# Low-rank mixture stage: a new order of TensorE's work and other PSUM banks for its outputs

### Which function is being tuned?

```python
logits = x @ Wg.T
probs = softmax(logits)
rw, sel = top_k(probs, 2)
rw = rw / rw.sum(-1)
base1, base3 = x @ W1.T, x @ W3.T             # 256 -> 896
a1_all = einsum('th,erh->ter', x, A1)         # 256 -> 8*32
a3_all = einsum('th,erh->ter', x, A3)
for k in range(2):
    mask = one_hot(sel[:, k], 8)
    x1 = base1 + einsum('ter,efr->tf', mask[..., None] * a1, B1)
    x3 = base3 + einsum('ter,efr->tf', mask[..., None] * a3, B3)
    x2 = silu(x1) * x3
    lora2 = einsum('ter,ehr->th', mask[..., None] * a2(x2), B2)
    out += (x2 @ W2.T + lora2) * rw[:, k]
x = x + out
```

### Which lines change?

All `w1`/`w3` products are split off as `base`; those of the feature tiles 0 and 1 are made ahead of the units. In half 0 the low products of both channel tiles stand ahead of the transposes of the routing rows; masks are spread ahead of the weights. In half 1 the base, mask, low and weight products are placed between and beside the down products of half 0, which are accumulated with a wait for each GpSimd sum. The banks are chosen by the tables `SELX`, `LOW`, `SEL` and `DOWN`. ScalarE copies masks ahead of weights; VectorE's first multiplication by the weights waits for their copies; counts of the semaphores follow.

```diff
+    DOWN = (4, 5), (2, 3)
+    SELX, LOW, SEL = [((0, 1), (6, 7)), ((2, 3), (6, 7))], [((4, 5), (2, 3)), ((6, 7), (4, 5))], [(6, 7), (2, 3)]
 # lora_vector, per half
-            e.wait_ge(*k["r_spread_out"].at(6 * h + 2 + 2 * c + 2))
+            e.wait_ge(*k["r_spread_out"].at(6 * h + 2 * c + 2))
+            if h:
+                e.wait_ge(*k["r_down"].at(2))
...
+            if x == 0:
+                e.wait_ge(*k["r_spread_out"].at(6 * h + 6))
 # lora_scalar: the two rwb copies now follow the four maskx copies
 # lora_tensor
-    for h in range(NH):
-        if h:
-            e.wait_ge(*k["r_product"].at(14))
-        (weights' spreads; per c: masks' spreads, low products)
-        e.wait_ge(*k["load_r"].at(112))
-        e.wait_ge(*k["r_low_masked"].at(8 * h + 8))
-        e.wait_ge(*k["r_spread_out"].at(6 * h + 6))
-        (units)
-        e.wait_ge(*k["r_y_sum"].at(7 * h + 7))
-        e.wait_ge(*k["r_low_sum"].at(2 * h + 2))
-        (down products, c = 0, 1, into banks 4 and 5)
+    def base(h, ft):
+        for j, w in enumerate((m.w1, m.w3)):
+            mm(e, banks[2 * (ft % 2) + j][:, :], [(w[:, c, tile(ft)], k.XC[:, c, half(h)]) for c in range(CT)], stop=False)
+    def down(h, c):
+        bank = banks[m.DOWN[h][c]][:, :]
+        for ft in range(FT):
+            e.wait_ge(*k["r_y_sum"].at(7 * h + ft + 1))
+            e.matmul(bank, m.w2[:, ft, tile(c)], m.ys[:, ft, :], start=ft == 0, stop=False, skip_group_check=True)
+        e.wait_ge(*k["r_low_sum"].at(2 * h + 2))
+        mm(e, bank, [(m.b2[:, x, tile(c)], m.u2[:, x, :]) for x in range(CT)], start=False).then_inc(k["r_down"].up(), 1)
+    low_products(0, 0)
+    low_products(0, 1)
     e.wait_ge(*k["r_hot"].at(2))
     rows_tensor(k, e, m.hot, 18, k["r_rows_turned"])
     e.wait_ge(*k["r_rows_ready"].at(1))
+    spread_masks(0, 0)
+    spread_masks(0, 1)
+    e.wait_ge(*k["load_r"].at(112))
+    e.wait_ge(*k["r_spread_out"].at(2))
+    base(0, 0)
+    e.wait_ge(*k["r_spread_out"].at(4))
+    spread_weights(0)
+    e.wait_ge(*k["r_low_masked"].at(8))
+    base(0, 1)
+    body(0)
+    e.wait_ge(*k["r_product"].at(14))
+    base(1, 0)
+    spread_masks(1, 0)
+    e.wait_ge(*k["r_low_sum"].at(2))
+    spread_masks(1, 1)
+    down(0, 0)
+    e.wait_ge(*k["r_spread_out"].at(10))
+    low_products(1, 0)
+    spread_weights(1)
+    down(0, 1)
+    e.wait_ge(*k["r_spread_out"].at(12))
+    base(1, 1)
+    e.wait_ge(*k["residual"].at(7))
+    low_products(1, 1)
+    e.wait_ge(*k["r_low_masked"].at(16))
+    body(1)
+    e.wait_ge(*k["r_product"].at(28))
+    for c in range(CT):
+        down(1, c)
```

More of the change, by code:

```diff
@@ L1680, in lora_vector @@
                     src = m.md[c][:, :] if i else m.maskx[:, 0, c, :]
-                    e.tensor_tensor(m.am[i][j][:, c, :], src, banks[4 + j][:, :], ALU.mult).then_inc(k["r_low_masked"].up(), 1)
+                    e.tensor_tensor(m.am[i][j][:, c, :], src, banks[m.LOW[h][c][j]][:, :], ALU.mult).then_inc(k["r_low_masked"].up(), 1)
         for x, (ft, i) in enumerate(units):
@@ L1706, in lora_vector @@
             e.wait_ge(*k["r_down"].at(2 * h + c + 1))
-            add_residual(k, e, h, c, banks[4 + c])
+            add_residual(k, e, h, c, banks[m.DOWN[h][c]])
 def lora_scalar(k, e):
@@ L1719, in lora_scalar @@
             e.wait_ge(*k["r_low_sum"].at(2))
-        for i in range(2):
-            e.wait_ge(*k["r_spread"].at(6 * h + i + 1))
-            e.copy(m.rwb[:, i, :], banks[i][:, :]).then_inc(k["r_spread_out"].up(), 1)
         for c in range(CT):
             for i in range(2):
-                e.wait_ge(*k["r_spread"].at(6 * h + 2 + 2 * c + i + 1))
-                e.copy(m.maskx[:, i, c, :], banks[2 + i][:, :]).then_inc(k["r_spread_out"].up(), 1)
+                e.wait_ge(*k["r_spread"].at(6 * h + 2 * c + i + 1))
+                e.copy(m.maskx[:, i, c, :], banks[m.SELX[h][c][i]][:, :]).then_inc(k["r_spread_out"].up(), 1)
+        for i in range(2):
+            e.wait_ge(*k["r_spread"].at(6 * h + 4 + i + 1))
+            e.copy(m.rwb[:, i, :], banks[m.SEL[h][i]][:, :]).then_inc(k["r_spread_out"].up(), 1)
         for x, (ft, i) in enumerate(units):
@@ L1752, in lora_tensor, with low_products, spread_masks @@
     token_logits_tensor(k, e, 3, m.wr, m.E, k["r_logits"])
+    e.wait_ge(*k["load_r_first"].at(64))
+    units = m.order()
+    at = {u: n for n, u in enumerate(units)}
+    def low_products(h, c):
+        for b, w in zip(m.LOW[h][c], (m.a1, m.a3)):
+            mm(e, banks[b][:, :], [(w[:, x, tile(c)], k.XC[:, x, half(h)]) for x in range(CT)]).then_inc(k["r_low"].up(), 1)
+    def spread_masks(h, c):
+        for i, b in enumerate(m.SELX[h][c]):
+            mm(e, banks[b][:, :], [(m.selx[:, i, c, :], m.rows[:, half(h)])]).then_inc(k["r_spread"].up(), 1)
@@ new lines, in spread_weights, with low @@
+    def spread_weights(h):
+        for i, b in enumerate(m.SEL[h]):
+            mm(e, banks[b][:, :], [(m.sel[:, i, :], m.rows[:, half(h)])]).then_inc(k["r_spread"].up(), 1)
+    def base(h, ft):
+        for j, w in enumerate((m.w1, m.w3)):
+            mm(e, banks[2 * (ft % 2) + j][:, :], [(w[:, c, tile(ft)], k.XC[:, c, half(h)]) for c in range(CT)], stop=False)
+    def low(h, ft, i):
+        e.wait_ge(*k["r_weighted"].at(14 * h + at[ft, i] + 1))
+        for c in range(CT):
+            last = e.matmul(banks[4 + 2 * i + c][:, :], m.a2[:, ft, tile(c)], m.y[i][ft % 3][:, :], start=ft == 0, stop=ft == FT - 1, skip_group_check=True)
+        last.then_inc(k["r_second"].up(), 1)
@@ new lines, in down, with body @@
+    def down(h, c):
[5 more added lines that the diff above has]
+        mm(e, bank, [(m.b2[:, x, tile(c)], m.u2[:, x, :]) for x in range(CT)], start=False).then_inc(k["r_down"].up(), 1)
+    def body(h):
+        for x, (ft, i) in enumerate(units):
+            b = 2 * (ft % 2)
+            if i == 0:
+                if ft >= 2:
+                    e.wait_ge(*k["r_product"].at(14 * h + at[ft - 2, 1] + 1))
+                if ft >= 2:
+                    base(h, ft)
+            else:
+                e.wait_ge(*k["r_product"].at(14 * h + at[ft, 0] + 1))
+            for j, lw in enumerate((m.b1, m.b3)):
+                last = mm(e, banks[b + j][:, :], [(lw[:, c, tile(ft)], m.am[i][j][:, c, :]) for c in range(CT)], start=False)
+            last.then_inc(k["r_up"].up(), 1)
+            if i == 1:
+                low(h, ft, 0)
+                if ft > 0:
+                    low(h, ft - 1, 1)
+        low(h, FT - 1, 1)
@@ L1755, in lora_tensor @@
     e.wait_ge(*k["r_rows_ready"].at(1))
-    e.wait_ge(*k["load_r_first"].at(64))
-    units = m.order()
-    at = {u: n for n, u in enumerate(units)}
-    for h in range(NH):
-        if h:
-            e.wait_ge(*k["r_product"].at(14))
[L1762 to L1774, removed]
-        e.wait_ge(*k["load_r"].at(112))
-        e.wait_ge(*k["r_low_masked"].at(8 * h + 8))
-        e.wait_ge(*k["r_spread_out"].at(6 * h + 6))
[L1779 to L1801, removed]
-        e.wait_ge(*k["r_y_sum"].at(7 * h + 7))
-        e.wait_ge(*k["r_low_sum"].at(2 * h + 2))
-        for c in range(CT):
-            mm(e, banks[4 + c][:, :], [(m.w2[:, ft, tile(c)], m.ys[:, ft, :]) for ft in range(FT)] +
-               [(m.b2[:, x, tile(c)], m.u2[:, x, :]) for x in range(CT)]).then_inc(k["r_down"].up(), 1)
```

### What did one profiled run look like?

One profiled execution on the slowest core, in us unless ns is written; L12 is line 12 of the kernel. 1 busy time (PEld: TensorE's weight loads), 2 busy tenths in 40 slices (PEclk: granted clock), 3 DMA queues, 4 the chain that ended last, 5 costly groups with the idle time before them and its releaser, 6 DMA issues. The chain is left out here.

```text
span 1920.9 us, 16324 instructions
## 1 busy us (share of the span) xinstructions
PE 1609.6 (84%) x5242; PEld 873.2 (45%) x5242; DVE 1241.3 (65%) x2009; ACT 910.7 (47%) x1615; POOL 335.5 (17%) x208
## 2 busy tenths in 40 slices
PE   5997788788879899867998989776678887799998
PEld 2564354376534344333444444333323332257776
DVE  7684574434336536538787877659679899855655
ACT  5544244433322112247787777724565543324443
POOL 1002232231001101100000000000027666412322
PEclk8997899876779999998998989876789898989999
DMA  2003762350120000010000010200100000011110
GB/s 74 1 1 99 265 225 98 70 91 1 34 100 0 0 0 0 1 59 25 25 16 32 14 33 1 76 18 1 46 0 1 0 1 1 5 68 56 47 56 22
DMA packets 40729, 79.81 MB, mean 42 GB/s; under 512 B 9058, under 2 KB 26420, under 8 KB 38342
## 3 DMA queue, kind: packets, MB, share of 16 engines
q1 hardware_dynamic: 35558, 53.08, 9.2%
q0 software_dynamic: 5088, 25.69, 3.9%
HBM read 70.49 MB, written 7.22 MB: 40 GB/s over the span
## 5 line engine op out<-in xcount | busy, mean ns | idle before, releaser
L2786 POOL TENSOR_TENSOR s_bu<-s_rep,s_du 128x1024 f32<-128x1024 f32 x64 | 150.8, 2357 | 697.8 <-ACT s_rep L2703 612.9
L2641 DVE TENSOR_TENSOR_SCAN s_bu<-bank,s_bu 128x1024 f32<-128x1024 f32 x64 | 145.9, 2280 | 14.1 <-ACT bank L2712 14.0
L2875 PE MATMUL bank<-s_bu,ident 128*128 128x512 f32 x256 | 132.8, 644 | 0.9 <-DVE s_dl L2588 0.2
L157 PE MATMUL bank<-e_xs,e_wsp 128*128 128x512 f32 x528 | 127.7, 391 | 0.7 <-issue 0.7
L2712 ACT ACTIVATE bank<-s_dl,s_an 128x510 f32<-128x510 f32 x128 | 82.8, 682 | 76.4 <-DVE s_bu L2641 76.3
L157 PE MATMUL bank<-r_am,r_b 128*128 128x512 f32 x240 | 109.8, 598 | 0.0
L157 PEld LDWEIGHTS bank<-e_xs,e_wsp 128*128 128x128 f32 x528 | 99.0, 188 | 22.8 <-issue 1.9
L157 PE MATMUL bank<-conditioned,g_wqk 128*128 128x512 f32 x160 | 88.2, 681 | 7.4 <-DVE g_wqk L1904 7.4
L1746 POOL TENSOR_TENSOR r_ys<-r_y,r_y 128x512 f32<-128x512 f32 x14 | 22.9, 1632 | 339.1 <-DVE r_y L1691 339.1
L1733 ACT ACTIVATE r_sl<-bank 128x512 f32<-128x512 f32 x28 | 16.7, 597 | 137.3 <-PE bank L157 134.2
L2657 DVE TENSOR_TENSOR s_bu<-s_bu,bank 128x1024 f32<-128x1024 f32 x64 | 76.5, 1195 | 7.4 <-PE bank L2806 7.4
(11 more groups left out here) (500 smaller groups left out, 3693.2 us busy)
## 6 DMA issues: line engine op xcount, KB each, us to landing
e_wgu<-in_e_gu SPq DMA_DIRECT2D x22, 256.0 KB, 2.7
b_vw<-b_values SPq DMA_DIRECT2D x48, 64.0 KB, 3.4
e_wd<-in_e_down SPq DMA_DIRECT2D x22, 128.0 KB, 2.6
r_w<-in_r_w SPq DMA_DIRECT2D x3, 896.0 KB, 8.0
g_wqk<-in_g_qk SPq DMA_DIRECT2D x4, 640.0 KB, 4.0
g_wgv<-in_g_gv SPq DMA_DIRECT2D x4, 640.0 KB, 4.0
g_wo<-in_g_wo SPq DMA_DIRECT2D x4, 512.0 KB, 3.5
m_sorted<-m_zero SPq DMA_DIRECT2D x1, 1920.0 KB, 13.2
```

Source lines behind the costliest of these rows:

```text
L157: last = e.matmul(out, lhs, rhs, start=start and n == 0, stop=stop and n == len(pairs) - 1, skip_group_check=True)
L2641: e.tensor_tensor_scan(b, flat(k.pairs[n % 2][:, :, :]), b, 0.0, ALU.mult, ALU.add).then_inc(k["s_scanned"].up(), 1)
L2786: e.tensor_tensor(m.bu[n % m.NBU][:, :, :], m.rep[:, 2 * np:2 * np + 2, :], m.du[:, et, half(h)].unsqueeze(1).to_broadcast([P, 2, HALF]), ...
L2875: summed = e.matmul(banks[6][:, :], k.ident[:, :], m.bu[(n - 1) % m.NBU][:, i, :], start=np == 0 and i == 0, stop=np == m.NP - 1 and i == ...
```

### How long did it take before?

| what | value |
| --- | --- |
| median of 3 runs | 1920.2 us (1915.66 to 1925.34) |
| the profiled execution | 1922.1 us, span 1920.9 us |
| PE busy over the span | 1609.6 us (84%) |
| VectorE (DVE) / ScalarE (ACT) / GpSimd (POOL) busy | 1241.3 / 910.7 / 335.5 us |
| 561 to 660 us (units of half 0): PE busy of 99 us, granted clock | 95.91 us, 0.97 |
| 668 to 686 us (down products of half 0): PE busy of 18 us, granted clock | 17.82 us, 0.83 |

### What did the forecast say?

The prediction took TensorE to bound the stage, busy 95.91 of 99 us in the units. Its terms, 13.5 + 9 + 6 - 3 = 25.5 us of gain, led to 1895 us, range 1886 to 1905.

### Did it help?

The edit saved 1.1% of the run time.

The changed kernel takes 1898.75 us (median of 4 runs, 1895.92 to 1900.15), the kernel before, run beside it, 1918.94 us (median of 4, 1915.66 to 1925.34). The ratio is 0.9889 with a 95% interval from 0.986 to 0.9918: faster by about 20 us. Forecast were 1895 us, within 1886 to 1905.

A forecast was written before the change was run, and what follows sets the result against it.

The forecast's parts named there:

- the start of half 0: Before half 0's units: low products in PE's wait, first tile's shared products beside the chain; gain 10 + 3.5 = 13.5 us.
- the router's wait: Start of half 0: PE waits 7.94 us for the router; 16 instructions of low products, 7 us, fit there.
- The chain of masks, copies and ten VectorE products: Start of half 0, after the routing rows at 540.6: what is left takes 2.6 + 6.8 us, until about 550.
- the first tile's shared products: Start of half 0: 8 instructions, 3.5 us, lie beside the chain of masks, copies and VectorE products.
- Between the halves: From last a2 product to half 1's units: 36.5 us instead of 38.5, including 7 us of shared products; gain 9 us.
- the slow start of the down products: Between the halves: 14 down products taking 9.17 against 6.17 us; this goes with the wait before it.
- The end: End of the stage: the 3.99 us wait and the slow start, 7.94 - 6.17, go; gain 6 us.
- The price in the units: Units of both halves: closer first units, with scans between them, make PE wait about 1.5 us in each half.
- The way to the other side: Half-clock low products (14 us) delay routing rows by 6 us, units stall; about 1932 us; chance of slower 0.02.
- The stall of the closer units: In the case for a slower kernel: the closer units stall on VectorE by 2 us each.

### Why was the prediction right, and where its sizes were off?

The gain is 20.2 us by the medians, 21.8 us in the stage of the trace; forecast were 25.5. The direction, the mechanism and the range hold; one term, the start of half 0, was 3.1 us too large, and another came out right because two errors cancelled.

**The main cause.** TensorE bounds this stage, and the change puts its work into its own waits. With the same 616 instructions its idle time in the stage falls from 27.6 to 13.4 us, 14.2 of the 21.8 us. The rest, 7.6 us, is busy time: the same instructions run at a granted clock of 0.95 instead of 0.92 of full speed, as they stand at the lower level (1.2 GHz) for less time. Behind a wait of 3.99 us for the folded sums, half 0's first 14 down instructions took 9.17 us, after the change, with no wait, 6.28. That the order and not the clock is the larger part was tried: with the old order and useless matmuls in its waits, the kernel took 1918.27 us against 1919.74 (ratio 0.9985, 0.9963 to 1.0007), and two traces of it gave back 8 us of the stage.

The Trainium skill, "TensorE: Matmul & The Clock Gate", section "HAM oscillation — how this bites in real kernels", says that a long wait between matmuls lets the clock fall and that the next work then starts cold. The traces agree in part: 9.17 us behind the wait, 6.25 us once it was filled, but also 6.25 us behind an unfilled wait of 3.95 us, with the start of half 0 alone moved.

**The start of half 0: predicted 13.5 us, measured 10.4.** The prediction moved the low products into the router's wait, and that held: they took 8.65 us, partly at the lower clock, and delayed the routing rows by 0.2 us at most (17.34 instead of 17.18 us from the router's first product to the first spread). The chain of masks, copies and ten VectorE products was sized at 9.4 us and took 551.87 - 542.92 = 9.0. What was mis-sized is the next step, that the first tile's shared products, at 3.5 us, lie beside that chain. PE's own row was the longer one: from start to start eight spread instructions (4.35 us), eight shared ones (6.25 us, mostly at the lower clock; 3.4 at full speed), and the four spreads of the weights (1.91 us), which the prediction left out of that row. At full speed these 20 instructions are by estimate 8.6 us (20 at 0.43, as the second tile's products show) and no longer than the chain, so it is the fall of the clock that made the row the longer one. So the second tile's products start 12.5 us after the first spread, not 9.4. Gain: 19.5 - 12.5 + 3.4 = 10.4 us. With this start alone the kernel took 1907.64 us (ratio 0.9918, 0.989 to 0.9946).

**Between the halves: predicted 9 us, measured 8.9, partly by luck.** From the last `a2` product to the units 36.45 us against 38.5, with 6.9 us of shared products already made: 2.0 + 6.9 = 8.9 us. The forecast was 36.5 us: 76 instructions, 33.5 us, and 3 us of waiting. There were 80 instructions, 35.3 us, and a wait of 1.38 us; the two errors cancel. That the slow start of the down products goes with the wait ahead of it held in this trace, but not always: in a kernel with the same order here and four useless instructions added at the start of half 0, the clock fell between the halves while PE was busy, the 14 down instructions took 9.15 us, and this way took 39.80 us. With the new order between the halves alone the kernel took 1916.08 us (0.9976, 0.9957 to 0.9995).

**The end: predicted 6 us, measured 5.93.** The wait of 3.99 us and the slow start of 1.77 us went. With the end alone moved, the same stretch was 15.45 us, as in the whole change, in a kernel of 1915.02 us.

**The price in the units: predicted 1.5 us in each half, measured 0.4 and 3.0** (the 10.4 and 8.9 us of the two starts, less the 10.0 and 5.9 us by which the stretches with the units became shorter). The new wait is there in both halves, 1.58 us for VectorE's product with the silu, since the first units follow each other sooner while scans stand between them on VectorE. The rest is the clock behind a later wait of 3.1 us, which both kernels have in both halves: the eight instructions behind it held PE for 6.56 us in half 0 and 5.22 in half 1 before, for 5.24 and 6.53 after. This is not a price of the change.

**Outside the stage.** Before the router's first product the changed kernel's trace is 2.2 us later, behind the last residual 2.9 us shorter (1094.0 against 1091.1 us). Nothing there was changed, and the two nearly cancel.

**The way to the other side** (low products at half clock that push back the routing rows by 6 us) came half true: they began at half clock, but took 8.65 us in all instead of 14, and the rows were 0.2 us late, not 6. The stall of the closer units was 1.58 us in each half, not 2. The time of 1932 us given for this case does not follow from the losses it names: with one stall in each half they would leave 13.5 - 6 + 9 + 6 - 4 = 18.5 us of gain.

What stays open is how much of the clock's 7.6 us is in the whole time: two traces of the kernel with useless matmuls in its waits show 8 us, the median of its ten runs shows none.

### What carries over to other kernels?

List an engine's waits in a stage where it is the bound, and the work behind them that depends on nothing that is waited for: products ahead of the masks, an accumulation that can begin before its last term is ready. The cost is banks and semaphore counts, and each place can be priced by itself: here 10, 7.5 and 5.9 us added up to the whole within 2 us. Where work is laid beside a chain, add up the bound engine's own row at both clock levels; in this case that row at the lower level, not the chain, set the start.

### What was not expected of the hardware?

The granted clock fell while PE was busy. Eight spread instructions in a row (18 rows by 512 columns) that began at full speed stand at 13 places in the eight traces of the kernel before, the changed one and the variants; at 11 of them the clock falls to its lower level during them or right behind, and the next eight full instructions take 5.36 to 6.36 us instead of 3.6, or the next fourteen 9.15 instead of 6.28. The other two stand between the halves, in the changed kernel and in the one with the new order between the halves alone; 128-row products had gone before them, as they had in several of the 11. Behind four such spreads in a row none of the traces shows it. In the kernel before it is at 690 us (5.40 us for eight), with no wait ahead:

```profile
686.73 1.98 PE L157 MATMUL bank<-r_rows,r_sel 18*128 18x512 f32 x4
...
688.55 1.88 PE L157 MATMUL bank<-r_rows,r_selx 18*128 18x512 f32 x4
...
690.35 5.40 PE L157 MATMUL bank<-conditioned,r_a 128*128 128x512 f32 x8
```

The Trainium skill, "TensorE: Matmul & The Clock Gate", section "HAM oscillation — how this bites in real kernels", tells of falls behind idle time. At four of the 11 places here a wait of 0.99 us stands right ahead of the spreads, at the other seven PE had no pause there. That spreads stand at each place does not show that they bring the fall; whether it is their few rows was not tried.

The time of one kernel also spread more than its medians suggest: the kernel with useless matmuls in the old order's waits ran between 1901.65 and 1921.21 us in ten runs, with a granted clock from 0.911 to 0.893 over the whole program, though from the first spread to the last residual it took the same 278.3 us in both traces.
